# Layer norm behind a selective scan: per-token statistics after a TensorE turn, and the u*D term added in the scan

## What was changed

The statistics of a token are taken with the tokens on the partitions. VectorE adds the two directions (before: GpSimd). TensorE turns the sum in eight transposes a chunk, into four PSUM blocks of 128 tokens by 192 channels. VectorE takes mean and variance of each block with `bn_stats` and `bn_aggr`; the logarithm and exponential for 1/deviation run on 128x4 values. ScalarE normalises out of PSUM with one scale and bias for each token, TensorE turns the result back in eight more transposes, and ScalarE applies ln_g and ln_b out of PSUM. The two matmuls with 1/192, the square, the centring and the multiplication by 1/deviation are gone. The term u*D is no longer added here, and u no longer loaded here: in the scan, two matmuls a chunk (steps 5 and 7) add diag(D)*u into the PSUM sums of y, with the u that lies there; the load of a later u goes from the chunk's first to its sixth B load and waits for them. The lags and rings are shorter.

```diff
-ADD, SUM, MEAN, CENTRE, SQUARE, VAR, RSTD, NORM, SCALE, GATE, OUT, RESIDUAL = 0, 0, 1, 2, 2, 3, 4, 5, 5, 6, 7, 8
-LATE = GATE - 2
+ADD, TURN, STATS, RSTD, SHIFT, NORM, BACK, SCALE, GATE, OUT, RESIDUAL = 0, 0, 1, 1, 2, 2, 2, 3, 3, 4, 4
+LATE = 0
-IN_RING, N_RING, G_RING, LATE_RING = 3, 3, 8, 4
+IN_RING, N_RING, G_RING, LATE_RING = 4, 2, 3, 4
+D_STEPS = (5, 7)
...
                 wait(sp, xdbl_psum, m - 1)
+                wait(sp, d_added, 2 * (m - 1))
...
-                    if p == 0 and c + 2 < NCH:
+                    if p == 5 and c + 2 < NCH:
                         load_u(c + 2)
...
-                for i, (of, where) in enumerate(((u_d, at), (yf_d, at), (yb_d, back))):
+                for i, (of, where) in enumerate(((yf_d, at), (yb_d, back))):
...
-            turns([(ADD, add_ways), (GATE, gate)])
+            turns([(GATE, gate)])
...
+            def one_over_deviation(c):
+                act.wait_ge(post_var, TB * (c + 1))
+                act.activation(rs[:, c % 2, :], tm[:, c % 2, :, 1], ACT.Ln, bias=eps).then_inc(post_ln, 1)
+                act.wait_ge(post_ln, c + 1)
+                act.activation(rs[:, c % 2, :], rs[:, c % 2, :], ACT.Exp, scale=-0.5).then_inc(post_rstd, 1)
+            def normalise(c):
+                act.wait_ge(post_shift, c + 1)
+                wait(act, post_back, 2 * (c - N_RING + 1))
+                for b in range(TB):
+                    act.activation(o_n[:, c % N_RING, b, :], bank[c % 2 * 2 + b // 2][:, b % 2 * D:(b % 2 + 1) * D], ACT.Identity,
+                                   bias=nm[:, c % 2, b:b + 1], scale=rs[:, c % 2, b:b + 1]).then_inc(post_norm, 1)
+            def scale_norm(c):
+                wait(act, post_out, c - G_RING + 1)
                 for j, n_ in halves:
+                    act.wait_ge(post_back, 2 * c + j + 1)
+                    act.activation(o_g[0:n_, c % G_RING, j, :], bank[4 + j][0:n_, :], ACT.Identity,
                                    bias=vec[0:n_, 4 + j:5 + j], scale=vec[0:n_, 2 + j:3 + j]).then_inc(post_scaled, 1)
-            turns([(RSTD, one_over_deviation), (SQUARE, square), (SCALE, scale_norm)])
+            turns([(NORM, normalise), (SCALE, scale_norm), (RSTD, one_over_deviation)])
...
+                    for j in range(2):
+                        dve.tensor_scalar(dg[:, j, :], ident, dsum[:, j:j + 1], None, ALU.mult)
...
+            def add_ways(c):
+                q = in_slot(c)
+                dve.wait_ge(post_in[q], 64 * (c // IN_RING + 1))
                 for j, n_ in halves:
+                    forward, backward_ = o_in[0:n_, q, 0, j, :], o_in[0:n_, q, 1, j, ::-1]
+                    dve.tensor_tensor(forward, forward, backward_, ALU.add).then_inc(post_sum, 1)
+            def token_statistics(c):
+                q = c % 2
+                for b in range(TB):
+                    dve.wait_ge(post_turned, 2 * c + b // 2 + 1)
+                    dve.bn_stats(st[:, b, :], bank[q * 2 + b // 2][:, b % 2 * D:(b % 2 + 1) * D]).then_inc(post_stats, 1)
+                for b in range(TB):
+                    dve.wait_ge(post_stats, TB * c + b + 1)
+                    dve.bn_aggr(tm[:, q, b, :], st[:, b, :]).then_inc(post_var, 1)
+            def shift(c):
                 dve.wait_ge(post_rstd, c + 1)
+                wait(dve, post_norm, TB * (c - 1))
+                dve.scalar_tensor_tensor(nm[:, c % 2, :], tm[:, c % 2, :, 0], -1.0, rs[:, c % 2, :], ALU.mult, ALU.mult) \
+                    .then_inc(post_shift, 1)
...
-            turns([(NORM, normalise), (SUM, add_input), (RESIDUAL, add_residual), (CENTRE, centre), (RESIDUAL, statistics)])
+            turns([(SHIFT, shift), (ADD, add_ways), (STATS, token_statistics), (RESIDUAL, add_residual), (RESIDUAL, statistics)])
...
+            def add_skip(c, j):
+                pe.wait_ge(u_in[c % 2], 64 * (c // 2 + 1))
+                n_ = halves[j][1]
+                pe.matmul(Y[2 * j][0:n_, :], dg[0:n_, j, 0:n_], uu[0:n_, c % 2, j, :], start=False, stop=True, skip_group_check=True) \
+                    .then_inc(d_added, 1)
...
                     add_to_delta(*made, exp_neg_done, ee)
+                if is_state(g) and g % N in D_STEPS:
+                    add_skip(g // N, D_STEPS.index(g % N))
...
+            def turn_sums(c):
+                wait(pe, post_norm, TB * (c - 1))
+                for b in range(TB):
+                    to = bank[c % 2 * 2 + b // 2]
+                    for j, n_ in halves:
+                        if b == 0:
+                            pe.wait_ge(post_sum, 2 * c + j + 1)
+                        col = b % 2 * D + j * 128
+                        mm = pe.matmul(to[:, col:col + n_], o_in[0:n_, in_slot(c), 0, j, b * 128:(b + 1) * 128],
+                                       cst[0:n_, K_ID:K_ID + n_], start=(b % 2 == 0 and j == 0), stop=True, is_transpose=True,
+                                       skip_group_check=True)
+                    if b % 2:
+                        mm.then_inc(post_turned, 1)
+            def turn_back(c):
+                pe.wait_ge(post_norm, TB * (c + 1))
+                wait(pe, post_scaled, 2 * c)
+                for j, n_ in halves:
+                    for b in range(TB):
+                        mm = turn(bank[4 + j][0:n_, b * 128:(b + 1) * 128], o_n[:, c % N_RING, b, j * 128:j * 128 + n_], b == 0)
+                    mm.then_inc(post_back, 1)
...
-            turns([(MEAN, mean), (VAR, variance), (OUT, project_out)])
+            turns([(OUT, project_out), (TURN, turn_sums), (BACK, turn_back)])
```

More of the change, by code:

```diff
@@ L170, in vmamba_then_s6 @@
         one_row = sb("one_row", [1, 128])
+        dg = sb("dg", [128, 2, 128])
+        st = sb("st", [128, TB, 6])
+        tm = sb("tm", [128, 2, TB, 2])
+        rs = sb("rs", [128, 2, TB])
+        nm = sb("nm", [128, 2, TB])
         bsum = sb("bsum", [128, NDIR, 4])
@@ L231, in vmamba_then_s6 @@
         f_wt = f_wt.rearrange("p (k m) -> p k m", k=2)
[L234 to L239, removed]
+        (o_n, o_g, o_z) = lay(L, [N_RING * TB * D, G_RING * 2 * T, LATE_RING * 2 * T])
+        (o_in,) = lay(27648, [IN_RING * 4 * T])
+        o_in = o_in.rearrange("p (q i j t) -> p q i j t", q=IN_RING, i=2, j=2)
+        o_n = o_n.rearrange("p (q b c) -> p q b c", q=N_RING, b=TB)
         o_g, o_z = (v.rearrange("p (q j t) -> p q j t", q=q, j=2) for v, q in ((o_g, G_RING), (o_z, LATE_RING)))
@@ L363, in vmamba_then_s6 @@
         post_z_in = [sem(f"post_z_in_{q}") for q in range(LATE_RING)]
-        post_ways_sum = sem("post_ways_sum")
+        d_added = sem("d_added")
         post_sum = sem("post_sum")
-        post_mean = sem("post_mean")
-        post_centred = sem("post_centred")
-        post_square = sem("post_square")
+        post_turned = sem("post_turned")
+        post_stats = sem("post_stats")
         post_var = sem("post_var")
@@ L371, in vmamba_then_s6 @@
         post_rstd = sem("post_rstd")
+        post_shift = sem("post_shift")
         post_norm = sem("post_norm")
+        post_back = sem("post_back")
         post_scaled = sem("post_scaled")
@@ L627, in load_sums @@
                 at, q = bass.ds(post[c] * T, T), in_slot(c)
-                wait(sp, post_sum, 2 * (c - IN_RING + 1))
+                wait(sp, post_turned, 2 * (c - IN_RING + 1))
                 if post[c] in (0, NCH - 1):
@@ L640, in _ @@
             sp.wait_ge(xdbl_psum, NCH)
+            sp.wait_ge(d_added, 2 * NCH)
             load_sums(0)
@@ L738, in _ @@
             barrier(pool, 1)
[L741 to L746, removed]
             def gate(c):
@@ L752, in gate @@
                     pool.wait_ge(post_scaled, 2 * c + j + 1)
-                    norm = o_n[0:n_, c % N_RING, j, :]
+                    norm = o_g[0:n_, c % G_RING, j, :]
                     pool.tensor_tensor(norm, norm, o_z[0:n_, c % LATE_RING, j, :], ALU.mult).then_inc(post_gated, 1)
-            turns([(ADD, add_ways), (GATE, gate)])
+            turns([(GATE, gate)])
             barrier(pool, 2)
@@ L933, in copy_y @@
                 act.wait_ge(y_added, TB * N * (c + 1))
+                act.wait_ge(d_added, 2 * (c + 1))
                 wait(act, y_stored, 64 * c)
@@ L984, in _ @@
             barrier(act, 1)
-            def square(c):
-                wait(act, post_var, c - 1)
-                for j, n_ in halves:
[L990 to L1006, removed]
+            def one_over_deviation(c):
[3 more added lines that the diff above has]
+                act.activation(rs[:, c % 2, :], rs[:, c % 2, :], ACT.Exp, scale=-0.5).then_inc(post_rstd, 1)
@@ L1154, in _ @@
                     dve.tensor_tensor(dsum[:, :], dps[:, :, 0], dps[:, :, 1], ALU.add)
+                    dve.drain()
+                    for j in range(2):
+                        dve.tensor_scalar(dg[:, j, :], ident, dsum[:, j:j + 1], None, ALU.mult)
                     dve.wait_ge(A_exped, 1)
@@ L1194, in _ @@
             barrier(dve, 1)
-            def add_input(c):
```

(17 more changed lines are left out.)

## The computation

```python
x = x + _L0_conv_ref(_gn(x), ...)       # below
x = x + _L1_conv_ref(_gn(x), ...)       # a second layer, not touched

def _L0_conv_ref(x, ...):
    ...                                  # project, 3x3 depthwise convolution, silu: xl; delta, Bm, Cm from it
    # scan, per step: h = exp(dt*A)*h + (dt*u_t)*B_t;  y = C_t . h + Dv * u_t
    y = _selective_scan(xl, delta, A, Bm, Cm, Dp)     # four groups of d channels: two forward, two flipped
    yh = jnp.transpose(y1 + y2 + y3 + y4, (0, 2, 3, 1))
    mu = yh.mean(-1, keepdims=True)      # over the 192 channels of a token
    var = ((yh - mu) ** 2).mean(-1, keepdims=True)
    yn = (yh - mu) * jax.lax.rsqrt(var + 1e-05) * ln_g + ln_b
    out = yn * jax.nn.silu(z) @ W_out
    return jnp.transpose(out, (0, 3, 1, 2))
```

## The kernel as it stood

| what | before |
|---|---|
| median of 3 runs | 3009.67 us (3003.97 to 3043.82) |
| the profiled execution | 3008.26 us |
| span of its slowest core | 3006.5 us |
| medians of the cores of die 0 and die 1 | 2997.7 and 2955.0 us |
| mean granted TensorE clock, die 0 and die 1 | 0.919 and 0.925 |
| busy over the span: VectorE, TensorE, ScalarE, GpSimd | 88%, 79%, 79%, 79% |
| scan instructions on VectorE (line 1185) | 1728 of 1260 ns, first at 214.8 us, last at 2320.2 us |
| idle time of VectorE ahead of them | 14.2 us |

### One profiled run, no edit

How to read it: one execution, slowest core, us unless ns; L and a number is a source line. 1 busy time by engine, 2 the same in 40 slices (tenths; PEclk the granted TensorE clock), 3 DMA queues, 4 the chain that set the end, 5 groups by cost and what they waited for, 6 DMA issues and landing times. The chain is left out here.

```text
span 3006.5 us, 42536 instructions; the slowest of 8 cores (2951.5 to 3006.5 us)
## 1 busy us (share of the span) xinstructions
PE 2360.7 (79%) x13246; PEld 1628.9 (54%) x13246; DVE 2649.1 (88%) x2390; ACT 2372.3 (79%) x3854; POOL 2368.9 (79%) x961
## 2 busy tenths in 40 slices
PE   5968888888888888888888888878866899871279
PEld 2726666656666666666666666666555222430269
DVE  5929999999999999999999999999998664799534
ACT  3449999999999999999999999999988233488422
POOL 2429999999999999999999999999997543301430
PEclk9989999999999999999999999999999555865589
DMA  3431221221111211112111111111111951446420
GB/s 85 117 100 39 58 57 39 61 55 45 61 52 51 64 48 50 57 40 70 54 44 61 47 46 58 47 48 52 45 38 51 250 135 37 163 172 236 150 80 11
DMA packets 90104, 223.61 MB, mean 74 GB/s; under 512 B 14540, under 2 KB 19542, under 8 KB 89271
## 3 DMA queue, kind: packets, MB, share of 16 engines
q1 hardware_dynamic: 84852, 207.44, 23.5%
q0 software_dynamic: 4224, 12.98, 1.5%
q10 hardware_dynamic: 804, 0.46, 0.1%
HBM read 144.12 MB, written 76.71 MB: 73 GB/s over the span
## 5 line engine op out<-in xcount | busy, mean ns | idle before, releaser
L1185 DVE TENSOR_TENSOR_SCAN arena<-bank,carry,arena 128x512 f32<-128x512 f32 x1728 | 2046.0, 1260 | 14.2 <-ACT bank L918 6.1
L729 POOL TENSOR_TENSOR arena<-arena 128x1536 f32<-128x1536 f32 x576 | 1976.7, 3513 | 0.0
L1504 PE MATMUL bank<-cst,arena 128*128 128x128 f32 x10368 | 1328.2, 277 | 385.4 <-ACT arena L928 181.6
L1504 PEld LDWEIGHTS bank<-cst,arena 128*128 128x128 f32 x10368 | 1145.0, 141 | 803.6 <-DVE arena L1185 633.2
L918 ACT ACTIVATE bank<-arena,aneg 128x512 f32<-128x512 f32 x1728 | 1195.9, 692 | 109.5 <-DVE arena L1185 107.6
L928 ACT ACTIVATE arena<-bank,cct 128x384 f32<-128x384 f32 x1152 | 649.7, 564 | 6.4 <-PE bank L1504 5.7
L1499 PE MATMUL bank<-arena,cst 128*128 128x512 f32 x648 | 334.4, 600 | 4.8 <-ACT arena L900 4.8
L708 POOL TENSOR_TENSOR arena<-arena 128x1024 f32<-128x1024 f32 x54 | 130.7, 2420 | 57.3 <-DVE arena L1173 57.3
L1272 DVE TENSOR_TENSOR_SCAN arena<-arena 128x768 f32<-128x768 f32 x88 | 155.6, 1810 | 7.9 <-DMA h_d<-arena 3.7
L1606 PE MATMUL bank<-arena 96*128 96x384 f32 x288 | 130.2, 615 | 34.0 <-DVE arena L1255 32.1
L1034 ACT COPY arena<-arena 128x1536 f32<-128x1536 f32 x48 | 133.5, 2843 | 6.9 <-DVE arena L1272 6.8
(11 more groups left out here) (139 smaller groups left out, 1883.5 us busy)
## 6 DMA issues: line engine op xcount, KB each, us to landing
arena<-bc_d SPq DMA_DIRECT2D x144, 512.0 KB, 4.3
h_d<-arena SPq DMA_DIRECT2D x96, 384.0 KB, 2.4
arena<-u_d SPq DMA_DIRECT2D x54, 256.0 KB, 3.9
arena<-u_d SPq DMA_DIRECT2D x54, 128.0 KB, 4.0
z_d<-arena SPq DMA_DIRECT2D x18, 256.0 KB, 2.0
u_d<-arena SPq DMA_DIRECT2D x4, 1152.0 KB, 6.4
yf_d<-arena SPq DMA_DIRECT2D x18, 256.0 KB, 4.1
yb_d<-arena SPq DMA_DIRECT2D x18, 256.0 KB, 4.1
```

The costliest lines, as they stand in the source:

```text
L729: pool.tensor_tensor(dbu[:, g % DBU_RING, ks, :], du[:, c % 2, ks, :], b, ALU.mult).then_inc(dBu_ready, 1)
L1185: dve.tensor_tensor_scan(h[:, g % H_RING, k, :], DA[k % 2][:, :], dbu[:, g % DBU_RING, k, :], carry[:, n, k:k + 1], ALU.mult, ALU.add).the ...
L1504: return pe.matmul(to, of, ident, start=first, stop=True, is_transpose=True, skip_group_check=True)
```

## Forecast, written ahead of the run

TensorE was taken to bind the stage behind the scan, before and, at a low clock, after the change. 82 us saved in the stage, less 7 us charged to the scan, gave 2935 us, range 2903 to 2966.

## Timing with the edit

New time over old: 0.9689, so faster.

| what | before | after |
|---|---|---|
| median | 3008.09 us (4 runs) | 2914.36 us (4 runs, 2906.06 to 2918.61) |
| the profiled execution, its span | 3008.26, 3006.5 us | 2918.61, 2916.8 us |
| scan instructions, first start to last start | 2105.4 us | 2105.6 us |
| stage: end of the scan's last turns to end of the last residual addition | 228.8 us | 138.5 us |

The ratio of after to before is 0.9689, with a 95% interval of 0.966 to 0.9719: 93.7 us less. The two profiled spans differ by 89.7 us, the two stages by 90.3 us: all of the gain lies in the stage behind the scan. (Times from here on leave out runs in which one die ran disturbed, at a lower clock than the other; without the one such run of the kernel before, 3043.82 us, its median is 3006.51 us and the gain 92.2 us.)

What follows compares the result with a forecast made beforehand.

Steps and rivals of the forecast that it cites:

- 82 in the stage: Stage behind the scan: it ends at 2474 us instead of 2556 us, 82 us saved.
- What bounds the stage before: Stage behind the scan: TensorE, busy throughout at granted clock 0.50, 11.9 us a chunk, 229 us in all.
- TensorE then needs 7.4 us a chunk: Stage after the change: two matmul pairs fewer (8 us), 16 transposes more (3.4 us); TensorE binds if the clock stays low.
- the full clock as its other case: Stage behind the scan: at full clock the transfers would bind and some 100 us be saved.
- The price of a chunk at the low clock: TensorE in the stage: 16 transposes at 0.21 us each, 3.4 us a chunk, within 7.4 us a chunk.
- Transfers of "about 6 us" a chunk: Stage's loads: 1.7 MB less 0.39 MB for u, at 215 GB/s about 6 us a chunk.
- The stage: 142 us from 2332 us on: Behind the scan: 14 turns of 7.4 us, four first turns of 4.5 and a 20 us drain, ending at 2474 us.
- The four short first turns of 4.5 us: Start of the stage behind the scan: four turns of 4.5 us before 14 turns of 7.4.
- VectorE at about 4.5 us a chunk: Stage behind the scan: VectorE needs about 4.5 us a chunk, with four statistics of 192 elements about 1 us.
- 7 us charged for the 36 matmuls in the scan: Scan: 36 matmuls of 1.02 us go into TensorE's slack, but late turns at softplus steps cost 7 us.
- The way to no gain: Added matmuls delay the scan 37 us; chain of 10 us a chunk saves only 35: 3012 us; within 2% 0.24, slower 0.03.

Runs made afterwards that it cites:

- the statistics alone: Kernel after with u loaded and u*D added behind the scan as before, no matmuls added in the scan: median 2950.50 us, ratio 0.9812 to the kernel before.

## Looking back

### Why the prediction was right, and where its reasons were not

Main cause. The stage behind the scan was held by TensorE at a granted clock of 0.50 (1.2 GHz), at which it needs 11.9 us a chunk for six matmuls of 2.0 us. Busy time by stretch of the kernel before, late in the stage, when the loads are nearly done:

```profile
2500.00:2520.00 20.00, 20.00 (x21) 4.85 (x22) 7.21 (x12) 6.67 (x11) 5.26 (x4) 0.50 0.16 42
```

TensorE is busy all the time and nothing else is near its limit. In the kernel after, transposes stand in place of two of the three pairs of matmuls, the granted clock is 0.75, and a chunk comes every 6.44 us. That the clock alone gives most of the gain is shown twice: the kernel before with 16 added transposes a chunk that compute nothing of use took 2945.77 us in place of 3008.33, its matmuls 1.1 us each at a clock of 0.97, and with the 64-row matmuls filled up to 128 rows with zeros it took 2941.32 us in place of 3009.52. What raised it in the kernel after, the new transposes or the missing matmuls, was not separated: leaving the second matmul of mean and variance out of the kernel before raised it too, to 0.70. Once TensorE no longer holds the stage, the transfers set most of the pace, and there the second half of the change pays: without the load of u the chunk needs 1.38 MB in place of 1.77. Filling the rows up and moving u*D to the scan, with mean and variance left as matmuls, took 2904.89 us; the change itself takes 2914.36. The new statistics are thus one way to free TensorE, and no better than leaving them as they were at the high clock.

Point by point:

- The time: 2935 us was forecast, 2914.36 measured, inside the range of 2903 to 2966. The forecast gain was 75 us (82 in the stage, less 7 charged to the scan); the two profiled executions differ by 89.7. The 14 us between them are the 7 us that the scan did not lose and 7 us by which the stage ended earlier.
- What bounds the stage before, TensorE at the low clock: right, in the trace and in the runs. With u*D moved to the scan alone, which halved VectorE's busy time there and cut the transfers, the kernel took 3000.1 us, 8 less.
- "TensorE then needs 7.4 us a chunk", at a clock that stays low, so that TensorE still binds: this is the step that failed. The clock did not stay: it was 0.75 from 2340 to 2440 us, and the chunk came every 6.44 us, for the most part at the pace of the transfers. The forecast named the full clock as its other case, with some 100 us saved, but put its number on the low one and credited the gain to the matmuls that were removed.
- The price of a chunk at the low clock was too small as well: 16 transposes took 4.6 us there (2362.71 to 2367.26 us) where 3.4 was estimated, and a round of TensorE's work 8.35 us in place of 7.4. Over the 14 turns of the sum that is 13 us which the clock's rise hid. That the time came so near is in part luck.
- Transfers of "about 6 us" a chunk, to bind only at full clock: the size was near (6.44 us, at 217 GB/s), and they set most of the pace at a clock of 0.75 already. The 215 GB/s behind it are no limit but a mean: in the kernel before the loads ran at 249 to 258 GB/s from 2340 to 2400 us, and at 134 from 2420 to 2440 us, where they had to wait for TensorE. With u*D and its load put back behind the scan the kernel took 2950.50 us, 36 more.
- The stage: 142 us from 2332 us on, an end at 2474 us, were forecast; it ended at 2467.07 us. The four short first turns of 4.5 us did not come: the first sums of two chunks lie 8.5 us apart, 7.21 of them a wait for the loads, and the sixteen turns after that took 6.44 us each.
- VectorE at about 4.5 us a chunk: right, 80.5 us of the stage's 138.5, 4.5 a chunk; the four statistics of a chunk took 1.14 us where about 1 us was forecast.
- 7 us charged for the 36 matmuls in the scan: mis-sized. The scan instructions run from first to last start in 2105.6 us where they took 2105.4: the added matmuls did not lengthen it.
- The way to no gain (every added matmul in full, 10 us a chunk): neither half came.

The parts don't add up, which is the sign of a bound that moves: u*D alone gave 8 us, the statistics alone 58, both together some 93. Moving u*D is worth 8 us while TensorE needs 11.9 us a chunk, and 36 us once it doesn't.

The Trainium skill, "TensorE: Matmul & The Clock Gate", section "Part 1: The HAM clock gate", says that the engine's default state is throttled, "and activity releases the throttle". By that rule alone the stage before, busy throughout, would have run at 2.4 GHz. The trace disagrees: on all eight cores the clock was 0.50 from 2360 to 2540 us with TensorE busy for 180.00 of the 180 us. With nothing but the rows of the second matmuls filled up it was 0.86 from 2340 to 2440 us.

### What to carry to other kernels

Look at the granted clock of the stage before pricing its TensorE work: a stage that is 100% busy at 0.50 may have a factor of two to give without anything being removed, as this one did, and a change that merely alters the mix of instructions can collect it and be credited for something else. Before rewriting a computation to relieve an engine, add a useless piece of what the rewrite would add, or pad what is there, and see whether that alone gives the gain. And price a saved transfer after the bound has moved, not before: here the part of the change that saved it was worth 8 us or 36.

### What the runs showed of the hardware that was not expected

- A sequence of float32 matmuls of 512 columns that alternates 128 and 64 contracted rows kept the clock at 0.50 while TensorE was 100% busy; the same sequence with 128 rows throughout was at 0.86, and at 0.98 with u*D moved to the scan, a matmul at 1.02 to 1.13 us for most of the stretch in place of 2.02 to 2.08. Padding with zeros made each matmul faster, not slower.
- Transposes bring the clock up or keep it there: 16 a chunk raised it from 0.50 to 0.97, and then the 64-row matmuls ran at 1.1 us too; the scan's last 48 transposes in the kernel before, 0.114 us each, ran at 1.00 (2321 to 2327 us). The Trainium skill, "TensorE: Matmul & The Clock Gate", section "Part 4: PE-mode transpose", says that the full clock "doesn't engage" for transposes; these runs, whose transposes are float32, disagree.
- Less work raised the clock as well: without the second matmul of mean and variance, TensorE was 60% busy and the clock 0.70.
- How fast the stage's transfers ran from 2340 to 2440 us went with how busy the DMA engines were kept: 246 to 252 GB/s at a DMA share of 1.03 to 1.06 in the kernel before with idle transposes, with 128 rows, or without the second matmuls of the means; 211 to 220 GB/s at 0.91 to 0.94 in the kernel after, in the same with u*D put back behind the scan, and in the kernel before with 128 rows and u*D in the scan. In the first three the queue that issues the loads waited about 27 of the 100 us for GpSimd's gate to free a buffer of z, in the other three 41 to 45 us. In the kernel after the loads of y stand in that queue behind those of z. Whether a deeper ring for z would take time off it was not tried.
